# Where the denominators' matmuls stand in TensorE's order: one attention layer behind three graph products

## The chip, the cores and the metric

The kernel runs on one core of one Trainium2 chip. The metric is the device time of one execution in microseconds (us). The kernel before took 3127.83 us, the median of three runs (3127.15 to 3133.25). From here on PE is TensorE's matmuls, PEld its weight loads, DVE is VectorE, ACT is ScalarE, POOL is GpSimd and SP is SyncE, as the profile has them.

## The reference, cut to what matters

Four graph layers follow each other on 4096 nodes of 128 features, with a residual and a layer norm behind each. The first three (message passing with small networks, a gated unit, a two-way convolution) are products with the 4096 x 4096 adjacency matrix and are not touched. The fourth is masked attention with four heads of 32 features:

```
q, k, v = x Wq + bq, x Wk + bk, x Wv + bv             # per head: n x 32
attn    = q k^T / sqrt(32)                            # 4 x n x n
m       = max over the row's neighbours of attn
e       = exp(attn - m) where adj != 0, else 0
out     = (e v) / sum(e)                              # values' sums, denominators
x_r     = x Ws + bs
beta    = sigmoid([out, x_r, out - x_r] Wb)
result  = layernorm(x + beta x_r + (1 - beta) out)
```

So each row of queries needs its maximum first (one pass over all scores), and then exponentials, the values' sums `e v` and the denominators `sum(e)` (a second pass over the scores, transposed).

## The kernel before

The attention layer takes the last 1.27 ms. It works in 8 chunks `c` of 512 queries (chunks 1 to 6 in a loop). In a chunk, `body` goes over 32 tiles `t` of 128 keys. For each tile TensorE makes four scores, one for each head: `score` (L1036) adds the mask by a bf16 matmul (L1043) and the product of keys and queries (L1045), into one of two PSUM banks. ACT takes the exponential into `E` (L949). `sum_values` (L1048, matmuls at L1054) then adds tile `t - 1` to the values' sums: one 32-column matmul for each head, side by side in the array.

The denominators take two tiles at a time, a pair. POOL adds the exponentials of the two tiles in two halves (L882), and `count_pair` (L1059, matmuls at L1065) sums that over the partitions with a matrix of ones. It waits for `pair_added`, which POOL's second half sets. It stands in odd tiles: at `t = 2q + 3` for pair `q` of this chunk, and at `t = 1` for the last pair of the chunk before.

Between these stand the side matmuls, the work for the next chunk: its queries, and above all the first pass over its scores (L1010), 128 in a chunk with 3 "maximum" items and more. `side_order` (L747) gives up to 4 of them to an even tile and 6 to an odd one. They go in turn through 4 PSUM banks: a side matmul waits until DVE has read the one four before it (L996). DVE reads each one in order (L1170 for scores, 0.6 us), and in even tiles, ahead of that tile's sides, it makes two masks: `mask_t` (L1143) for a later tile of this chunk and `mask_q` (L1148) for the next chunk's rows. Behind the last score of a block of 128 queries, DVE also takes the row maxima (L1204 to L1207).

POOL's adding of a pair is held back until the masks of its even tile are made:

```
877: pool.wait_ge(exp_done, HEADS * (NT * c + 2 * q + 1) + 2 * hp + 2)
878: pool.wait_ge(summed, NT * c + 2 * q + 1)
880: pool.wait_ge(mask_t_ready, min(PAIRS * c + q + 3, PAIRS * NC))
881: pool.wait_ge(mask_q_ready, min(4 * (QT * (c + 1) + 1) + q + 2, 4 * NT))
```

So pair `q` is added during tile `2q + 2`, behind that tile's masks, and counted in tile `2q + 3`. The order in each engine is that of its program. In an odd tile TensorE's order is: scores 0 and 1, sides 0 and 1, score 2, side 2, score 3, the values' matmuls, sides 3 and 4, the denominators' matmuls, side 5.

Of the kernel before, what the change touches and what calls it, by code (L numbers as in the profile page):

```python
# [76 lines left out]
def graph_kernel(nc, x, adj, adj_t, weights, bias_cols, bias_rows, wq_rep, wk_rep, bq_rep, bk_rep,  # L77
                 wv, ws_perm, wb_cols, out):
    ctx = ExitStack()
    with ctx:  # L80
# [660 lines left out]
        def side_bank(c, j):  # L741


            first = {0: PREP, NC: FINISH}.get(c, 0) if isinstance(c, int) else 0
            return bank(SIDE_BANKS + (first + j) % SIDES)

        def side_order(with_prep, with_finish):  # L747


            order = [[] for _ in range(NT)]  # L750
            if with_prep:
                order[0] += [("x",)] + [("query", h) for h in range(HEADS)]
                order[XR_AT] += [("xr",)]
            if with_finish:
                order[LOGIT_AT] += [("logit",)]
                order[TURN_AT] += [("turn",)]
            if with_prep:
                rest = []
                for t in range(QT):
                    for u, (h, kc) in enumerate((h, kc) for h in range(HEADS) for kc in range(KC)):  # L760
                        rest.append(("score", t, h, kc))
                        if t > 0 and u == 7:
                            rest.append(("maximum", t - 1))
                t = 1
                while rest:

                    busy = {1: 2, DIVIDE_AT[0]: 2, LOGIT_AT: 1, MIX_AT: 2, XR_AT: 1, TURN_AT: 2, NORM_AT: 1}
                    count = (4 if t % 2 == 0 else 6) - busy.get(t, 0)
                    order[t] += rest[:count]
                    rest, t = rest[count:], t + 1  # L770
                assert t < NT
                order[t] += [("maximum", QT - 1)]
            return order

        def side_base(c):

            if isinstance(c, int) and c == 0:
                return PREP
            return (PREP - FINISH) + (PREP + FINISH) * c
# [14 lines left out]
        with nc.Block() as block:  # L794
# [175 lines left out]
            def _(pe):  # L970
# [58 lines left out]
                def sides(items, c, base, j):  # L1029
                    for item in items:  # L1030
                        chunk = c - 1 if item[0] in ("logit", "turn") else c + 1
                        side(item, chunk, base + j, side_bank(c, j))
                        j += 1
                    return j

                def score(c, t, h):  # L1036

                    if t == 0 and h == 0:
                        pe.wait_ge(queries_ready, c + 1)
                    if t % 2 == 0 and h == 0:  # L1040
                        pe.wait_ge(mask_t_ready, (NT // 2) * c + t // 2 + 1)
                    at_least(pe, exp_done, HEADS * (NT * c + t) + h - 1)
                    nc.tensor.matmul(bank(h % 2), ident_b[:, :], mask_t[:, (t // 2) % 2, t % 2, :],  # L1043
                                     start=True, stop=False)
                    nc.tensor.matmul(bank(h % 2), K[0:98, h, t * P:(t + 1) * P], QB[0:98, h, :],  # L1045
                                     start=False, stop=True).then_inc(scores_done, 1)

                def sum_values(c, t):  # L1048

                    pe.wait_ge(exp_done, HEADS * (NT * c + t + 1))  # L1050
                    if t == 0:
                        at_least(pe, sums_read, c)
                    for h in range(HEADS):
                        mm = nc.tensor.matmul(bank(OUT_BANK)[h * C:(h + 1) * C, :], values[:, t, h * C:(h + 1) * C],  # L1054
                                              E[:, exp_slot(t), h * CHUNK:(h + 1) * CHUNK],
                                              start=(t == 0), stop=(t == NT - 1))
                    mm.then_inc(summed, 1)

                def count_pair(c, q):  # L1059

                    pe.wait_ge(pair_added, 2 * (PAIRS * c + q + 1))
                    if q == 0:
                        at_least(pe, denoms_read, c)
                    for h in range(HEADS):
                        mm = nc.tensor.matmul(bank(DEN_BANK)[h * C:(h + 1) * C, :], ones[:, :],  # L1065
                                              E[:, q % 2, h * CHUNK:(h + 1) * CHUNK],
                                              start=(q == 0), stop=(q == PAIRS - 1))
                    mm.then_inc(counted, 1)

                def body(c, with_prep, with_finish):  # L1070

                    order = side_order(with_prep, with_finish)
                    j, base = 0, side_base(c)
                    for t in range(NT):
                        items = order[t]
                        if t == 0:
                            j = sides(items[0:1], c, base, j)
                            if with_finish:
                                sum_values(c - 1, NT - 1)
                            for h in range(HEADS):  # L1080
                                j = sides(items[1 + h:2 + h], c, base, j)
                                score(c, t, h)
                            continue
                        score(c, t, 0)
                        score(c, t, 1)
                        j = sides(items[0:2], c, base, j)
                        score(c, t, 2)
                        j = sides(items[2:3], c, base, j)
                        score(c, t, 3)
                        sum_values(c, t - 1)  # L1090
                        j = sides(items[3:5], c, base, j)

                        if t % 2 == 1 and t > 1:
                            count_pair(c, (t - 3) // 2)
                        elif t == 1 and with_finish:
                            count_pair(c - 1, PAIRS - 1)
                        j = sides(items[5:], c, base, j)

                pe.wait_ge(keys_split, HEADS * NC)
                pe.wait_ge(values_ready, NC)  # L1100
# [1 line left out]
                sides(prep, -1, 0, 0)  # L1102
                pe.wait_ge(setup_pool, 7 + NC)
                body(0, True, False)
                with pe.Fori(1, NC - 1) as c:
                    body(c, True, True)
                body(NC - 1, False, True)
                sum_values(NC - 1, NT - 1)
                count_pair(NC - 1, PAIRS - 1)
                base = side_base(NC - 1) + FINISH  # L1110
# [234 lines left out]
```

## Time and profile before

| | us |
|---|---|
| median of three runs | 3127.83 |
| the profiled execution's own time | 3127.81 |
| its span, first to last instruction | 3126.0 |
| PE busy | 2957.2 (95%) |
| DVE busy | 2453.2 (78%) |
| ACT busy | 1738.5 (56%) |
| POOL busy | 1450.8 (46%) |

A busy share is an average over four layers with different limits; what a change in the attention layer is worth has to be read there, that is from 1850 us on. Matmuls are pipelined, so an instruction's own duration says little: the distance between the starts of two groups says what the first one costs. A timeline row merges neighbouring instructions of one line (x8 are the 8 matmul records of one `sum_values` or `count_pair`), and a bracket at its end is the idle time of its engine before it and what ended that.

### The profile page before, as it was taken

How to read it: one execution, taken by the hardware profiler on the slowest of the kernel's cores; microseconds unless marked ns; L12 is line 12 of the kernel's file. 1: busy time of each engine (PE TensorE's matmuls, PEld its weight loads, DVE VectorE, ACT ScalarE, POOL GpSimd, SP SyncE). 2: the span in 40 equal slices, each digit the busy share in tenths (PEclk: the TensorE clock that was granted, in tenths of full speed). 3: DMA queues.
4: the chain of work that ended last, by engine and by line, in shares of the span. 5: the costliest groups of instructions: out<-in, count | busy, mean ns of one | idle time of the engine just before them, and what ended most of it. 6: DMA issues, size and time to landing. Idle time of an engine off the chain costs nothing. (4 is left out here: it accounts for less than half of the span.)

```text
span 3126.0 us, 41892 instructions
## 1 busy us (share of the span) xinstructions
PE 2957.2 (95%) x13414; PEld 1823.8 (58%) x13536; DVE 2453.2 (78%) x3700; ACT 1738.5 (56%) x1877; POOL 1450.8 (46%) x823
## 2 busy tenths in 40 slices
PE   7999999999999998989988889999999999999997
PEld 6788777787787776668876434333433333333432
DVE  6888887888888977788888987786868687777821
ACT  5676666666665665657654214544444444544464
POOL 4445544555564434345544105444444445454564
PEclk9999999999999999999999769999999999999998
DMA  9999999999988786779984233233323324232220
GB/s 358 354 348 342 335 342 326 342 341 339 346 331 308 282 302 243 253 276 359 355 293 170 74 109 120 99 109 108 112 96 105 115 82 139 82 126 94 80 76 24
DMA packets 134505, 679.72 MB, mean 217 GB/s; under 512 B 13088, under 2 KB 18592, under 8 KB 68768
## 3 DMA queue, kind: packets, MB, share of 16 engines
q1 hardware_dynamic: 132640, 675.33, 60.1%
q8 instruction: 125, 2.05, 0.3%
q10 hardware_dynamic: 1664, 1.72, 0.2%
q14 instruction: 76, 0.62, 0.1%
HBM read 674.90 MB, written 2.10 MB: 217 GB/s over the span
## 5 line engine op out<-in xcount | busy, mean ns | idle before, releaser
L550 DVE TENSOR_TENSOR adj_lo<-raw,adj_hi 128x2048 fp32r<-128x2048 f32 x512 | 1201.2, 2367 | 237.6 <-ACT adj_hi L370 233.4
L370 ACT ACTIVATE adj_hi<-raw 128x2048 fp32r<-128x2048 f32 x512 | 978.3, 1916 | 479.7 <-DMA raw<-adj_t_dram 307.3
L882 POOL TENSOR_TENSOR E<-E 128x1024 f32<-128x1024 f32 x256 | 603.5, 2377 | 743.0 <-DVE mask_q L1148 628.3
L949 ACT ACTIVATE E<-psum 128x512 f32<-128x512 f32 x1024 | 577.1, 596 | 579.5 <-PE psum L1045 520.3
L1170 DVE CUSTOM_DVE_ANT_0 masked<-psum,mask_q 128x512 bf16<-128x512 f32 x1024 | 658.2, 687 | 158.0 <-PE psum L1010 157.3
L450 PE MATMUL psum<-adj_hi,x_hi 128*128 128x512 f32 x2048 | 587.5, 409 | 37.3 <-POOL x_lo L333 20.6
L457 PE MATMUL psum<-adj_lo,x_hi 128*128 128x512 f32 x2048 | 557.5, 394 | 16.3 <-DVE adj_lo L550 16.0
L1045 PE MATMUL psum<-QB,K 98*128 98x512 f32 x1024 | 561.8, 584 | 2.1 <-ACT E L949 2.1
L453 PE MATMUL psum<-adj_hi,x_lo 128*128 128x512 f32 x2048 | 557.4, 395 | 2.6 <-issue 2.6
L450 PEld LDWEIGHTS psum<-adj_hi,x_hi 128*128 128x128 f32 x2048 | 387.8, 192 | 146.4 <-issue 38.0
L457 PEld LDWEIGHTS psum<-adj_lo,x_hi 128*128 128x128 f32 x2048 | 387.0, 190 | 107.1 <-DVE adj_lo L550 25.9
L1010 PE MATMUL psum<-K,QA 96*128 96x512 f32 x1024 | 427.1, 476 | 16.6 <-DVE QA L1162 7.4
L453 PEld LDWEIGHTS psum<-adj_hi,x_lo 128*128 128x128 f32 x2048 | 391.4, 191 | 87.0 <-issue 3.0
L1010 PEld LDWEIGHTS psum<-K,QA 96*128 96x128 f32 x1024 | 199.5, 201 | 296.2 <-DVE maxima L1170 236.9
L1043 PE MATMUL psum<-mask_t,ident_b 128*128 128x512 bf16 x902 | 352.4, 391 | 8.8 <-ACT E L949 8.8
L331 POOL CAST x_hi<-U 128x256 fp32r<-128x256 f32 x128 | 185.9, 1452 | 346.8 <-PE psum L457 345.2
L1043 PEld LDWEIGHTS psum<-mask_t,ident_b 128*128 128x128 bf16 x1024 | 99.6, 97 | 318.7 <-ACT E L949 174.2
L1054 PE MATMUL psum<-E,values 128*32 128x512 f32 x2048 | 275.8, 611 | 0.0
L331 POOL CAST x_hi<-V 128x256 fp32r<-128x256 f32 x96 | 126.2, 1315 | 285.5 <-PE psum L457 285.4
L333 POOL TENSOR_TENSOR x_lo<-U,x_hi 128x256 fp32r<-128x256 f32 x128 | 206.0, 1609 | 18.8 <-POOL x_hi L331 0.4
L1045 PEld LDWEIGHTS psum<-QB,K 98*128 98x128 f32 x1024 | 206.7, 202 | 11.0 <-issue 10.9
L333 POOL TENSOR_TENSOR x_lo<-V,x_hi 128x256 fp32r<-128x256 f32 x96 | 162.8, 1696 | 14.2 <-POOL x_hi L331 0.4
(139 smaller groups left out, 1818.7 us busy)
## 6 DMA issues: line engine op xcount, KB each, us to landing
raw<-adj_t_dram SPq DMA_DIRECT2D x448, 1024.0 KB, 7.0
raw<-adj_dram SPq DMA_DIRECT2D x64, 1024.0 KB, 6.9
raw_q<-adj_dram SPq DMA_DIRECT2D x128, 512.0 KB, 4.7
raw_t<-adj_t_dram SPq DMA_DIRECT2D x128, 512.0 KB, 3.7
out_dram<-y SPq DMA_DIRECT2D x8, 256.0 KB, 2.5
w_sb<-weights_dram ACTq DMA_DIRECT2D x1, 960.0 KB, 9.1
X<-x_dram SPq DMA_DIRECT2D x1, 256.0 KB, 3.0
rows<-bias_rows_dram ACTq DMA_DIRECT2D x3, 64.0 KB, 11.2
```

The costliest lines, as they stand in the source:

```text
L333: pool.tensor_tensor(x_lo[:, slots, :], source[:, n:n + 2, :], x_hi[:, slots, :].bitcast(F32), ALU.subtract)\
L370: act.activation(adj_hi[:, slot, :], raw[:, slot, :], ACT.Copy, **sums)\
L450: nc.tensor.matmul(accumulator(hs, b), x_hi[:, slot, :], adj_hi[:, slot, b * BANK:(b + 1) * BANK], start=first, stop=False)
L453: nc.tensor.matmul(accumulator(hs, b), x_lo[:, slot, :], adj_hi[:, slot, b * BANK:(b + 1) * BANK], start=False, stop=False)
L457: mm = nc.tensor.matmul(accumulator(hs, b), x_hi[:, slot, :], adj_lo[:, slot, b * BANK:(b + 1) * BANK], start=False, stop=final)
L550: nc.vector.tensor_tensor(adj_lo[:, slot, :], raw[:, slot, :], adj_hi[:, slot, :].bitcast(F32), ALU.subtract)\
L882: pool.tensor_tensor(E[:, q % 2, part_], E[:, q % 2, part_], E[:, 2 + q % 2, part_], ALU.add)\
L949: act.activation(E[:, exp_slot(t), h * CHUNK:(h + 1) * CHUNK], bank(h % 2), ACT.Exp)\
L1010: mm = nc.tensor.matmul(dst, QA[0:96, h, t * P:(t + 1) * P], K[0:96, h, kc * CHUNK:(kc + 1) * CHUNK], start=True, stop=True)
L1043: nc.tensor.matmul(bank(h % 2), ident_b[:, :], mask_t[:, (t // 2) % 2, t % 2, :], start=True, stop=False)
L1045: nc.tensor.matmul(bank(h % 2), K[0:98, h, t * P:(t + 1) * P], QB[0:98, h, :], start=False, stop=True).then_inc(scores_done, 1)
L1170: nc.vector.tensor_tensor_reduce(out=masked[:, j % 4, :], in0=src, in1=mask_q[:, t % 2, kc * CHUNK:(kc + 1) * CHUNK], scale=1.0, scalar=FLOOR,
```

## The change

In every tile behind the first of a chunk, `count_pair` is issued right behind `sum_values`; the sides 3 and 4, which stood between them, follow both, with side 5. Nothing else moves: DVE's, ACT's, POOL's and SP's programs are the same.

```diff
                         score(c, t, 3)
                         sum_values(c, t - 1)
-                        j = sides(items[3:5], c, base, j)
-
                         if t % 2 == 1 and t > 1:
                             count_pair(c, (t - 3) // 2)
                         elif t == 1 and with_finish:
                             count_pair(c - 1, PAIRS - 1)
-                        j = sides(items[5:], c, base, j)
+                        j = sides(items[3:], c, base, j)
```

## Rows read from the trace of the kernel before

**Rows 1.** The page: engines' busy time; chain that ended last; DMA issues.
```profile
PE 2957.2 (95%) x13414; PEld 1823.8 (58%) x13536; DVE 2453.2 (78%) x3700; ACT 1738.5 (56%) x1877; POOL 1450.8 (46%) x823
...
PE psum L1010 7%; PE psum L1045 7%; PE psum L1054 7%; PE psum L1043 6%; PE psum L1065 4%; DVE masked L1170 2%; POOL E L882 1%; PE psum L1005 1%; PE psum L981 1%; ACT E L949 1%; DVE mask_q L1148 1%; PE psum L1015 0%; DVE maxima L1170 0%; PE psum L1020 0%; DVE mask_t L1143 0%
...
raw_q<-adj_dram SPq DMA_DIRECT2D x128, 512.0 KB, 4.7
```
**Rows 2.** Busy time by stretch, chunk 2: engines, TensorE's granted clock, DMA, GB/s.
```profile
2177.00:2326.00 149.00, 145.21 (x753) 58.82 (x767) 119.69 (x331) 72.06 (x126) 73.62 (x33) 1.00 0.32 110
```
**Rows 3.** Timeline, tiles 21 and 22 of chunk 1: start, length, engine, line.
```profile
2113.47 1.06 PE L1054 MATMUL psum<-E,values 128*32 128x512 f32 x8
...
2114.46 0.73 PE L1010 MATMUL psum<-K,QA 96*128 96x512 f32 x2
2115.01 0.69 DVE L1170 CUSTOM_DVE_ANT_0 masked<-psum,mask_q 128x512 bf16<-128x512 f32 x1 [0.90 <-PE psum L1010]
...
2115.13 1.07 PE L1065 MATMUL psum<-E,ones 128*32 128x512 f32 x8
...
2116.12 0.50 PE L1010 MATMUL psum<-K,QA 96*128 96x512 f32 x1
...
2116.51 0.59 PE L1045 MATMUL psum<-QB,K 98*128 98x512 f32 x1
2116.66 0.69 DVE L1170 CUSTOM_DVE_ANT_0 masked<-psum,mask_q 128x512 bf16<-128x512 f32 x1 [0.34 <-PE psum L1010]
...
2117.28 0.69 DVE L1143 TENSOR_SCALAR mask_t<-raw_t 128x1024 bf16<-128x1024 f32 x1
...
2117.88 0.69 DVE L1148 TENSOR_SCALAR mask_q<-raw_q 128x1024 bf16<-128x1024 f32 x1
...
2118.74 4.71 POOL L882 TENSOR_TENSOR E<-E 128x1024 f32<-128x1024 f32 x2 [4.93 <-DVE mask_q L1148]
...
2123.11 1.06 PE L1054 MATMUL psum<-E,values 128*32 128x512 f32 x8
```
**Rows 4.** Timeline of chunk 2, tile 29, with no side between the two groups.
```profile
2315.25 1.07 PE L1054 MATMUL psum<-E,values 128*32 128x512 f32 x8
...
2316.13 1.04 PE L1065 MATMUL psum<-E,ones 128*32 128x512 f32 x8
...
2317.14 0.58 PE L1045 MATMUL psum<-QB,K 98*128 98x512 f32 x1
```
**Rows 5.** Timeline of chunk 2, tile 5: pair sum, values, count.
```profile
2193.07 4.70 POOL L882 TENSOR_TENSOR E<-E 128x1024 f32<-128x1024 f32 x2 [7.15 <-DVE mask_q L1148]
...
2195.18 1.06 PE L1054 MATMUL psum<-E,values 128*32 128x512 f32 x8
...
2197.83 1.06 PE L1065 MATMUL psum<-E,ones 128*32 128x512 f32 x8 [0.92 <-POOL E L882]
```
**Rows 6.** Timeline of chunk 2: pair sum and count of tile 3; pair sum of tile 29.
```profile
2180.65 4.72 POOL L882 TENSOR_TENSOR E<-E 128x1024 f32<-128x1024 f32 x2 [14.18 <-DVE mask_q L1148]
...
2187.75 1.07 PE L1065 MATMUL psum<-E,ones 128*32 128x512 f32 x8
...
2311.08 4.71 POOL L882 TENSOR_TENSOR E<-E 128x1024 f32<-128x1024 f32 x2 [4.93 <-DVE mask_q L1148]
```
**Rows 7.** Timeline, DVE: row maxima in tile 22 (chunk 1) and tile 15 (chunk 2).
```profile
2121.17 2.30 DVE L1207 SCALAR_TENSOR_TENSOR spread<-row_max,spread 128x4 f32<-128x4 f32 x1
...
2250.20 0.19 DVE L1204 TENSOR_REDUCE row_max<-maxima 128x4 f32<-128x32 f32 x1
...
2250.78 0.69 DVE L1170 CUSTOM_DVE_ANT_0 masked<-psum,mask_q 128x512 bf16<-128x512 f32 x1
```
**Rows 8.** Timeline, PE at the boundary of chunks 2 and 3.
```profile
2327.69 0.66 PE L1001 MATMUL psum<-ident,xc 128*128 128x128 f32 x4 [2.81 <-issue]
```
**Rows 9.** Timeline, chunk 0, tile 5: pair sum and count.
```profile
1874.76 4.71 POOL L882 TENSOR_TENSOR E<-E 128x1024 f32<-128x1024 f32 x2 [4.35 <-DVE mask_q L1148]
...
1880.21 1.06 PE L1065 MATMUL psum<-E,ones 128*32 128x512 f32 x8
```

## The prediction

> **What bounds the kernel now.** I read the page first, for what fills the end; then the busy time of the stretch that the change touches, because a share over the whole span mixes four layers; and then the timeline of single pairs. The page shows PE busy for 95% of the span, and a chain that ended last whose largest shares lie on PE's attention lines [rows 1]. In tiles 1 to 31 of chunk 2, PE is busy for 145.2 of 149 us at the full granted clock, DVE for 119.7, POOL for 73.6 and ACT for 72.1 [rows 2]. So PE sets the pace, DVE has a fifth of its time left and POOL half. The reader is to see in the timeline why that half is less than it looks: POOL's 4.7 us for a pair start behind DVE's masks and have to end ahead of the count, in each pair anew.
>
> A pair without anything special lasts 9.64 us, from one odd tile's values' matmuls to the next odd tile's (2113.47 to 2123.11) [rows 3]. I call S the start of the values' matmuls in an odd tile, C that of the count, E the first score product of the next tile, and Z the end of POOL's second half. Then C - S = 2115.13 - 2113.47 = 1.66, E - C = 2116.51 - 2115.13 = 1.38, E - S = 3.04 [rows 3].
>
> **Part 1, on PE alone: a gain.** In tile 29 no side stands between the two groups and none behind: C - S = 2316.13 - 2315.25 = 0.88, and the next score product comes 2317.14 - 2316.13 = 1.01 behind the count [rows 4]. So one side behind a count costs 1.38 - 1.01 = 0.37, and two sides between the groups cost 1.66 - 0.88 = 0.78. What a second and a third side behind a count cost, no row shows: I take 0.23 us, by which a row of two sides is longer than a row of one (0.73 against 0.50) [rows 3]; with the whole 0.37 each it would be 0.28 more. So E - C becomes 1.38 + 2 x 0.23 = 1.84, and E - S becomes 0.88 + 1.84 = 2.72: 0.32 less. Odd tiles with sides on both ends are 3 to 27, 13 in a chunk, in the 7 chunks that prepare another one: 91 x 0.32 = 29.1 us. Tile 1 has one side between the groups and none behind: 1.66 - 0.23 + 1.01 = 2.44 becomes 0.88 + 1.38 = 2.26, 0.2 in 6 chunks, 1.2 us. PE alone would gain 30 us. The last chunk has no such sides.
>
> The Trainium skill says under "Key Properties" of "TensorEngine Tiling (Array Packing)" that a change of the tiling mode, not of the tile alone, drains TensorE. The 32-column groups and the full-width sides are two modes, the trace's 0.78 against 2 x 0.23 for the same two sides agrees, and by that rule alone the time would be that of the first rival below.
>
> **Part 2, the wait that comes earlier.** The count needs Z, and is asked for 0.78 us sooner behind S. In tile 3 of chunk 2 there is room: Z = 2180.65 + 4.72 = 2185.37, C = 2187.75 [rows 6]. In tile 5 there is none: Z = 2193.07 + 4.70 = 2197.77, C = 2197.83, and PE stood idle for 0.92 us [rows 5]. So a count can follow Z by 0.06; I use 0.05. The margins C - Z of the 13 odd tiles 5 to 29 of chunk 2, the first and the last of which are these 0.06 and 2316.13 - 2315.79 = 0.34 [rows 4 to 6], read in order: 0.05, 0.31, 0.75, 1.14, 0.05, 1.17, 0.05, 1.29, 1.32, 1.74, 1.18, 1.32, 0.34. Five of them, ahead of tile 29 where nothing moves, are under 0.78, so there PE would wait, and behind the waiting count now stand three sides and the next tile's scores, in PE's order.
>
> **Part 3, the loop.** That wait comes back. A side behind the count starts 0.99 after C (2116.12), DVE takes it up 0.54 later (2116.66), and needs 0.62 to the mask (2117.28); the masks follow, POOL starts at 2118.74 and ends at 2123.45 [rows 3]. From C to the next Z that is 8.32 us. Before, side 5 alone is in this path: sides 3 and 4 are read while PE counts (from 2115.01) [rows 3]. Now all three come behind the count. PE delivers them every 0.23, DVE reads one each 0.61 to 0.62, so the masks, and with them POOL's start, come 2 x 0.615 = 1.23 later behind C. Nothing hides that: DVE is waiting when side 5 comes (its 0.34 idle) [rows 3], and waits more with sides 3 and 4 withheld. The loop becomes 8.32 + 1.23 + 0.05 = 9.60. PE's own way round would be 9.64 - 0.32 = 9.32. So in an ordinary pair the 0.32 are lost in the wait, down to 0.04; and wherever the loop carries more DVE work (divide, row maxima, mixing, the norm: the pairs with small margins), it costs.
>
> The sum for chunks 1 to 5: tile 1 and tile 3 run ahead by 0.2 and 0.78, so C of tile 3 is 0.99 early. Every later count follows Z, and each loop grows by 1.28 less its old margin: for tile 5 by 1.23, to +0.24, and for the 12 loops on to tile 29 by 12 x 1.28 less the other 12 margins (10.66), 4.70. Four loops differ. In tile 15 the row maxima stand between the reads of sides 4 and 5 (2250.20, 2250.78) [rows 7] and join the path: before, they held side 5 back by 0.26 of their 0.6, so 0.34 more. Sides of another kind are in the path of tiles 9 and 17: -0.13 and +0.10. In tile 22 DVE's row maxima are held for 2.30 us until POOL ends (2123.47 against 2123.45) [rows 3, 7], and DVE is then full up to the masks, so Z of tile 25 follows Z of tile 23: 1.74 - 1.18 = 0.56 in place of 0.10, +0.46. Together 0.24 + 4.70 + 0.77 = 5.7 us later at tile 29, and nothing gives it back: PE paces the chunk's end, with its own 2.81 us of issue there [rows 8].
>
> Chunk 0 has no finishing work of an earlier one, and so larger margins: 0.75 in tile 5 (1874.76 + 4.71 against 1880.21) [rows 9], 13.89 in the 12 behind it. It ends at -0.78 + 0.54 + 1.47 + 0.90 (the differing loops, without tile 9's) + 0.76 (tile 9, where PE's own way is the later) = 2.9. Chunk 6 makes no query mask from its tile 20 on; its last margins are 0.5 longer, PE's own way takes over and it ends at 4.6. Chunk 7 has no change. Sum: 2.9 + 5 x 5.7 + 4.6 = 36.0 us.
>
> The profiled execution took 3127.81, 1.8 us more than its span of 3126.0 and the same as the median 3127.83; I predict 3127.8 + 36 = 3164 us.
>
> **What lies beside the path.** ACT's exponentials follow the scores and it is busy for half the time. Loads of mask data are issued when a mask is made, one buffer ahead of use; with 4.7 us to land [rows 1] against a pair of 9.6 they stay hidden, and would show as idle DVE before a mask otherwise. In tile 9 PE may find DVE behind with the side banks by some 0.6 us; the count waits longer there anyhow.
>
> **The rivals.**
> First, faster: the count's earlier place costs no wait, because POOL's sums are ready, and PE keeps the 30 us: 3097. It decides where Z lies under S + 0.88 everywhere; seven of the margins ahead of tile 29 are for it, five against, and the loop of 9.60 against 9.32 most of all. 7%.
> Second, about the same: the counts wait for Z, but Z stays where it is against S, since the masks don't move. Then tiles 5, 13 and 17 lose 0.46, 0.46 and 0.67 (the three sides behind the wait), tile 7 loses 0.2, and the other nine gain some 0.33 each: -1.2 us for a chunk, 3120. For it speaks DVE's idle fifth; against it that DVE's order puts the masks behind side 5. With part of the move it ends within 0.2%. 8%.
> Third, slower by more: three sides at 0.37 and a loop with 0.15 us more in each of 84 turns (a count that follows Z by 0.2): 36 + 13, 3177. It is the forecast with another size, and within its range.
>
> **How the numbers follow.** The forecast, the loop with POOL's late sums, has 85%; its own range is 3144 to 3182: 0.2 us less or 0.2 more for each of the 84 loops would be 17 us, and the rest is for the turns that differ. The range 3138 to 3182 leaves out the first two rivals and little more. Of this kernel 0.2% (6.3 us) can be told from no change. Slower by more than that: nearly all of the forecast's share, 84%. Within: 6%, from the second rival with part of the move. Faster: 10%, the first rival and the rest of the second.
>
> **What would show it.** In the changed profile: C - S of 0.88 in tile 3 (part 1); three sides behind the count and E - C of 1.84; in nearly every tile from 5 to 27 an idle PE before the count that ends 0.05 behind POOL's second half (part 2); 9.55 us from C to the next Z in an ordinary pair, of which 4.7 are POOL's (part 3); ordinary pairs of 9.60 us; chunks 1 to 5 longer by 5.7. A pair of 9.32 would make part 3 wrong, and with it the sign; a Z that doesn't move against S, the second rival.

## The result, and the profile after

The changed kernel took 3176.63 us (median of four runs, 3171.19 to 3181.14) against 3128.52 for the kernel before (its median with a fourth run): a ratio of 1.015, with an interval of 1.0131 to 1.017. That is 48 us slower where 36 were forecast.

The profiled execution took 3181.14 us, with a span of 3179.4. The page of the profile after, its engines' busy time and the chain that ended last (compare [rows 1]):

```profile
PE 2969.5 (93%) x13536; PEld 1836.4 (58%) x13536; DVE 2448.7 (77%) x3700; ACT 1739.6 (55%) x1877; POOL 1435.8 (45%) x823
...
POOL E L882 5%; PE psum L1010 4%; PE psum L1054 4%; PE psum L1043 4%; PE psum L1065 4%; PE psum L1045 4%; DVE masked L1168 3%; DVE mask_q L1146 1%; ACT E L949 1%; PE psum L1005 1%; PE psum L981 1%; DVE maxima L1168 1%; DVE mask_t L1141 0%; DVE QA L1179 0%; PE psum L1015 0%
```

No engine has more to do: PE's 122 more records are ones that the trace of the kernel before lacks (its weight loads, PEld, number 13536 in both). What is new is in the chain: POOL's adding, 1% of it before, has become its largest part, and DVE's reads and masks stand in it too. (DVE's lines moved up by two: L1168 is the read, L1141 and L1146 are the masks.) The idle time of PE ahead of the counts, by line, first the kernel before and then the changed one (columns: busy us, mean ns, idle us before, releaser):

```profile
L1065 PE MATMUL psum<-E,ones 128*32 128x512 f32 x1024 | 136.1, 604 | 16.5 <-POOL E L882 15.9
```
```profile
L1065 PE MATMUL psum<-E,ones 128*32 128x512 f32 x1024 | 138.9, 615 | 52.4 <-POOL E L882 48.6
```

An ordinary pair of the changed kernel, tiles 21 to 23 of chunk 2, in the timeline (compare [rows 3]):

```profile
2299.70 1.06 PE L1065 MATMUL psum<-E,ones 128*32 128x512 f32 x8
2300.70 0.97 PE L1010 MATMUL psum<-K,QA 96*128 96x512 f32 x3
2301.23 0.69 DVE L1168 CUSTOM_DVE_ANT_0 masked<-psum,mask_q 128x512 bf16<-128x512 f32 x1 [2.06 <-PE psum L1010]
...
2301.85 0.69 DVE L1168 CUSTOM_DVE_ANT_0 masked<-psum,mask_q 128x512 bf16<-128x512 f32 x1
...
2302.46 0.69 DVE L1168 CUSTOM_DVE_ANT_0 masked<-psum,mask_q 128x512 bf16<-128x512 f32 x1
...
2303.07 0.69 DVE L1141 TENSOR_SCALAR mask_t<-raw_t 128x1024 bf16<-128x1024 f32 x1
...
2304.53 4.71 POOL L882 TENSOR_TENSOR E<-E 128x1024 f32<-128x1024 f32 x2 [4.88 <-DVE mask_q L1146]
...
2308.13 1.06 PE L1054 MATMUL psum<-E,values 128*32 128x512 f32 x8
...
2309.30 0.16 PEld L1065 LDWEIGHTS psum<-E,ones 128*32 128x32 f32 x8 [1.01 <-POOL E L882]
2309.30 1.06 PE L1065 MATMUL psum<-E,ones 128*32 128x512 f32 x8
```

Read it in a circle. The count starts at 2299.70; three sides follow 1.00 later; DVE, idle for 2.06 us until then, reads the three back to back and reaches the mask at 2303.07, which is 3.37 behind the count where it was 2.15 [rows 3]. POOL starts behind the masks and ends at 2309.24, 9.54 behind the count. The next count starts 0.06 later, and 1.17 behind its values' matmuls where 0.88 was free. From count to count it is 9.60 us.

Then the part that the forecast did not have. Tile 5 of chunk 2, the timeline of PE and POOL (compare [rows 5]), and the busy time by stretch around it (columns after the stretch's length: PE, PEld, DVE, ACT, POOL, granted clock, DMA share, GB/s):

```profile
2209.29 4.67 POOL L882 TENSOR_TENSOR E<-E 128x1024 f32<-128x1024 f32 x2 [6.51 <-DVE mask_q L1146]
...
2210.67 1.06 PE L1054 MATMUL psum<-E,values 128*32 128x512 f32 x8
...
2214.02 1.69 PE L1065 MATMUL psum<-E,ones 128*32 128x512 f32 x8 [2.28 <-POOL E L882]
...
2215.64 1.65 PE L1010 MATMUL psum<-K,QA 96*128 96x512 f32 x3
...
2217.18 0.85 PE L1045 MATMUL psum<-QB,K 98*128 98x512 f32 x1
```
```profile
2210.00:2214.00 4.00, 1.74 (x11) 0.36 (x10) 3.12 (x9) 1.19 (x2) 3.97 (x2) 1.00 0.74 254
2214.00:2218.00 4.00, 3.98 (x15) 1.49 (x15) 1.53 (x5) 0.00 (x0) 0.00 (x0) 0.57 0.01 4
2218.00:2222.00 4.00, 4.00 (x23) 1.76 (x21) 3.97 (x10) 2.28 (x4) 1.24 (x1) 1.00 0.18 35
```

PE stood idle for 2.28 us. Behind that the granted clock is 0.57 over 4 us, near the lower of its two levels, 1.2 GHz, and then full again. The count's eight records take 1.69 instead of 1.06, the sides follow 1.62 behind it instead of 1.00, and E - C is 2217.18 - 2214.02 = 3.16 instead of 1.84. The clock falls in the same way behind tile 5 in chunks 1 to 6 and behind tile 13 in chunks 3 to 6 (0.72 over 6 us in each), and not behind tile 13 in chunks 1 and 2.

### The profile page after: what moved, and what is told of

It is laid out like the page before. It is cut to its first block and busy times, and to the rows that moved or that the text cites. A ratio compares the mean times of both kernels' runs of the same rounds, so it can differ in the third digit from the quotient of the medians.

```text
span 3179.4 us, 42014 instructions
## 1 busy us (share of the span) xinstructions
PE 2969.5 (93%) x13536; PEld 1836.4 (58%) x13536; DVE 2448.7 (77%) x3700; ACT 1739.6 (55%) x1877; POOL 1435.8 (45%) x823
## 5 line engine op out<-in xcount | busy, mean ns | idle before, releaser
L1168 DVE CUSTOM_DVE_ANT_0 masked<-psum,mask_q 128x512 bf16<-128x512 f32 x1024 | 649.8, 686 | 211.3 <-PE psum L1010 208.9
L1010 PE MATMUL psum<-K,QA 96*128 96x512 f32 x1024 | 415.7, 477 | 20.2 <-DVE maxima L1168 9.4
L1043 PE MATMUL psum<-mask_t,ident_b 128*128 128x512 bf16 x1024 | 404.3, 395 | 10.7 <-ACT E L949 10.7
L331 POOL CAST x_hi<-U 128x256 fp32r<-128x256 f32 x128 | 170.3, 1331 | 368.4 <-PE psum L457 367.0
L1065 PE MATMUL psum<-E,ones 128*32 128x512 f32 x1024 | 138.9, 615 | 52.4 <-POOL E L882 48.6
```

Source lines behind the costliest of these rows:

```text
L1010: mm = nc.tensor.matmul(dst, QA[0:96, h, t * P:(t + 1) * P], K[0:96, h, kc * CHUNK:(kc + 1) * CHUNK], start=True, stop=True)
L1168: nc.vector.tensor_tensor_reduce(out=masked[:, j % 4, :], in0=src, in1=mask_q[:, t % 2, kc * CHUNK:(kc + 1) * CHUNK], scale=1.0, scalar=FLOOR,
```

## The experiments

All of them are variants of the changed kernel; the ratios are to the kernel before.

**Sides 3 and 4 ahead of both groups.** This keeps the new neighbourhood and takes the two sides from behind the count.

```diff
+                        if t % 2 == 1:
+                            j = sides(items[3:5], c, base, j)
                         sum_values(c, t - 1)
...
-                        j = sides(items[3:], c, base, j)
+                        j = sides(items[5 if t % 2 == 1 else 3:], c, base, j)
```

> Sides 3 and 4 go ahead of the values' matmuls, and the count still stands right behind these. PE's matmuls and their changes of form are those of the changed kernel; only side 5 is left behind the count. The loop (sides behind the count hold back DVE's masks and so POOL's pair sum): from the count to the next end of POOL's sum 8.32 us in an ordinary pair instead of 9.55, no idle PE ahead of the count there, pairs of 9.32; tiles 5, 13 and 17 still wait, as long as in the kernel before. 91 x 0.32 us less than before: about 3098. Rival, the adjacency itself (counting right behind the values is what costs, wherever the sides stand): no better than the changed kernel, 3165 to 3180.

Measured: 3114.24 us against 3129.92, a ratio of 0.9958 (0.9936 to 0.9979). PE's timeline of an ordinary pair, the counts of tiles 19 and 21 of chunk 2 at the two ends:

```profile
2257.73 1.04 PE L1065 MATMUL psum<-E,ones 128*32 128x512 f32 x8
...
2267.04 1.04 PE L1065 MATMUL psum<-E,ones 128*32 128x512 f32 x8
```

A pair has 9.3 us, and the end of POOL's sum comes 8.3 behind the count, as expected: it isn't the neighbourhood that costs, it is what stands behind the count. The time is not the 3098 of the expectation, and that was my sum: the loops into tiles 5, 13 and 17 are POOL's and DVE's and keep their length (10.06 into tile 5, 10.08 before), so they gain nothing, and the pair with the row maxima of tile 22 got longer, 10.90 from count to count instead of 10.05. There the values' matmuls now stand behind sides 3 and 4, and PE waits 0.96 us for DVE to empty their banks: DVE's last operation on the row maxima is held for 2.30 us, until POOL's sum ends (2275.36 against 2275.34).

**DVE's masks ahead of its reads of sides 3 to 5.** TensorE's order is that of the changed kernel; only DVE's changes. `masks` makes both masks of an even tile, as the lines that it replaces did.

```diff
...
+                        if t % 2 == 1 and 3 <= t < NT - 1:
+                            j = sides(order[t][:3], c, base, j)
+                            at_least(dve, side_read, base + j - 1)
+                            masks(c, t + 1, with_prep)
+                            j = sides(order[t][3:], c, base, j)
...
```

> TensorE's order as in the changed kernel, three sides behind the count; DVE makes the next even tile's masks ahead of its reads of sides 3 to 5 instead of behind them. The loop: POOL starts some 3 us behind the values' matmuls and is done before the next count asks, so no count waits, tiles 5, 13 and 17 included; ordinary pairs of 9.32; 30 us less than before for the matmuls and up to 16 for the waits that the kernel before had: 3083 to 3098, and some of it lost where DVE's mixing and dividing now meet POOL's sums. Rival, the plain wait (PE loses its time by three sides that stand in its own order behind a late count, and the masks have no part in it): POOL ends where it ended against the values' matmuls, and the time stays within 3160 to 3185.

Measured: 3126.86 us, a ratio of 0.9996 (0.9983 to 1.0008). PE's idle time ahead of the counts:

```profile
L1065 PE MATMUL psum<-E,ones 128*32 128x512 f32 x1024 | 136.5, 605 | 3.4 <-POOL E L882 3.4
```

With the same order on TensorE, 49 us of waiting and the whole loss are gone, and ordinary pairs take 9.28 us. So the plain wait is refuted: the masks' place behind the three reads is what makes POOL late. The gain of 30 to 45 us did not come, for a reason near to one that I had named and priced at little: I had DVE's mixing and dividing meet POOL's sums, and it is its row maxima that do. In tile 16 of chunk 2 two small operations on the row maxima, on 128 x 4 elements, took 1.11 and 2.29 us; they end with POOL's first and second half (2246.27 and 2248.62), and with POOL idle they took 0.17 each. In tile 8 one of them took 2.20; the reciprocal of the dividing took 0.95 us with POOL adding and without. DVE then falls behind and PE waits for its reads, 0.87 and 1.14 us in tile 16 and 1.50 in tile 8. The pair around tile 16 has 12.47 us instead of 9.67, that around tile 8 12.54 instead of 11.28. A part of the former is the clock: behind PE's two waits it is 0.57 over 4 us, and the count stands 1.71 behind the values' matmuls instead of 0.88.

```profile
2243.91 4.71 POOL L882 TENSOR_TENSOR E<-E 128x1024 f32<-128x1024 f32 x2 [3.33 <-DVE mask_q L1146]
...
2245.21 1.11 DVE L1203 TENSOR_SCALAR spread<-row_max 128x4 fp32r<-128x4 f32 x1
...
2246.35 2.29 DVE L1205 SCALAR_TENSOR_TENSOR spread<-row_max,spread 128x4 f32<-128x4 f32 x1
```

**POOL adds half of each pair.** The denominators of the second and the fourth head leave out every other tile.

```diff
-                            part_ = slice(2 * hp * CHUNK, 2 * (hp + 1) * CHUNK)
+                            less = slice(2 * hp * CHUNK, (2 * hp + 1) * CHUNK)
...
-                            pool.tensor_tensor(E[:, q % 2, part_], E[:, q % 2, part_], E[:, 2 + q % 2, part_], ALU.add)\
+                            pool.tensor_tensor(E[:, q % 2, less], E[:, q % 2, less], E[:, 2 + q % 2, less], ALU.add)\
```

> The changed kernel, but POOL adds half of each pair's columns (one head of two), so a pair's sum takes about 2.4 us instead of 4.7 and the denominators leave out what isn't added. The loop: 9.55 - 2.35 = 7.2 us from count to the next end of the sum, under PE's own 9.32, so hardly any count waits: 3083 to 3098. Rival, the cost is in DVE's later reads (PE waits for side banks, not for POOL): no change, 3165 to 3180.

Measured: 3088.53 us, a ratio of 0.987 (0.9846 to 0.9894). Count and next sum of an ordinary pair of chunk 2:

```profile
2266.20 1.04 PE L1065 MATMUL psum<-E,ones 128*32 128x512 f32 x8
...
2271.00 2.52 POOL L882 TENSOR_TENSOR E<-E 128x512 f32<-128x512 f32 x2 [6.76 <-DVE mask_q L1146]
```

From the count to the end of the next sum it is 7.32 us, the pair takes 9.28, and PE waits ahead of counts for 2.5 us in all. DVE's late reads are the same as in the changed kernel (the mask 3.34 behind the count, 3.37 there), and without a slow POOL behind them they cost nothing. The loop needs both halves.

**POOL without its two waits for the masks.**

```diff
-                            pool.wait_ge(mask_t_ready, min(PAIRS * c + q + 3, PAIRS * NC))
-                            pool.wait_ge(mask_q_ready, min(4 * (QT * (c + 1) + 1) + q + 2, 4 * NT))
```

> The changed kernel without POOL's two waits for the masks: a pair is added as soon as its exponentials and the values' matmuls are done. The loop is open: POOL starts about 1 us behind the values' matmuls and ends some 5.7 behind them, no count waits, and PE's 30 us come through, 3083 to 3098, unless POOL's sums and DVE's masks now hold each other up: with each pair's masks up to 2.3 us late DVE is nearly full, and the time is 3100 to 3140. Rival, the plain wait: it also gets rid of the late sums, so the same; the rival that the adjacency costs by itself: 3160 or more.

Measured: 3232.62 us, a ratio of 1.0322 (1.0293 to 1.035), worse than any range that I gave. The counts wait for 3.2 us in all, so that part held. What is new is in the masks, as this timeline of chunk 2, tiles 19 and 20, shows:

```profile
2305.99 4.72 POOL L880 TENSOR_TENSOR E<-E 128x1024 f32<-128x1024 f32 x2 [5.28 <-PE psum L1052]
...
2308.98 2.28 DVE L1139 TENSOR_SCALAR mask_t<-raw_t 128x1024 bf16<-128x1024 f32 x1
2311.18 0.68 DVE L1144 TENSOR_SCALAR mask_q<-raw_q 128x1024 bf16<-128x1024 f32 x1
```

A mask of 0.69 us takes 2.28 when it meets POOL's adding: it ends 0.55 behind POOL's 2310.71. The Trainium skill says under "Who interferes with whom" of "SBUF — State Buffer" that VectorE in its modes with two ports and GpSimd take one shared pair of ports in turn, for the whole instruction; the trace agrees, 2.28 us against 0.69. An ordinary pair takes 10.0 us, where the loop had 9.60, and the pair into tile 9 of chunk 2 14.62 instead of 11.78. The clock falls here too (0.61 over 4 us behind tile 15 of chunk 2), and how much of the 56 us over the changed kernel is the masks' and how much the clock's is open. So POOL's waits for the masks also keep the two engines apart, and opening the loop at this place costs more than the loop.

**PE kept busy in the longest waits.** Eight matmuls without a use ahead of the count in tiles 5 and 13, into the bank that side 3 overwrites.

```diff
+                        if t in (5, 13) and with_finish and with_prep:
+                            at_least(pe, side_read, base + j + 1 - SIDES)
+                            for _ in range(8):
+                                nc.tensor.matmul(side_bank(c, j), K[0:96, 0, 0:P], K[0:96, 0, 0:CHUNK],
+                                                 start=True, stop=True)
```

> The changed kernel with eight idle-time matmuls (96 rows, 512 columns, 0.23 us each, into the bank that side 3 writes next) ahead of the count in tiles 5 and 13 of chunks 1 to 6, where PE stood idle for about 2.4 us; they fit into that wait. Theory (behind the longest waits the granted clock fell to half, and that is what the forecast left out): the clock stays at full speed in tiles 5 and 13, E - C of tile 5 falls from 2.6 to 3.4 us to 1.84, the waits themselves stay, and the time is about 9 us under the changed kernel: 3163 to 3170. Rival (the three sides behind that count wait for DVE or for their banks): E - C of tile 5 stays at 2.6 or more and the time at 3172 to 3182.

Measured: 3156.51 us, a ratio of 1.0095 (1.0074 to 1.0116) against 1.0131 to 1.017 for the changed kernel: 33 us over the kernel before instead of 48, some 15 us less, for more work. Tile 5 of chunk 2, timeline and then busy time by stretch:

```profile
2203.36 2.11 PE L1094 MATMUL psum<-K 96*128 96x512 f32 x8
...
2205.77 1.06 PE L1065 MATMUL psum<-E,ones 128*32 128x512 f32 x8 [0.30 <-POOL E L882]
...
2207.61 0.59 PE L1045 MATMUL psum<-QB,K 98*128 98x512 f32 x1
```
```profile
2202.00:2206.00 4.00, 3.70 (x22) 1.76 (x25) 2.82 (x9) 0.99 (x2) 3.71 (x2) 1.00 0.63 226
2206.00:2210.00 4.00, 4.00 (x22) 1.90 (x14) 2.70 (x7) 1.45 (x3) 0.00 (x0) 1.00 0.00 0
```

The count still waits for POOL (it stands 3.41 behind the values' matmuls), the clock stays at 1.00, and E - C is 1.84. So the three sides behind that count waited neither for DVE nor for a bank. It was more than the 9 us expected. The rest is at the chunk boundaries: in the two profiled executions the distances from the count of tile 3 to that of tile 29, summed over the chunks, differ by 8.8 us, and those from tile 29 to the next chunk's tile 3 by 10.0 (these two executions are further apart than the medians). At the one of chunks 2 and 3 the granted clock is 0.83 over 10 us in the kernel before and in the changed one, and 1.00 here; it falls at four of the five inner boundaries before, at all five in the changed kernel and at one here. Why it holds there too is open.

**The change in tiles 19 to 27 alone.**

```diff
+                        between = 3 if t >= 19 else 5
+                        j = sides(items[3:between], c, base, j)
...
-                        j = sides(items[3:], c, base, j)
+                        j = sides(items[between:], c, base, j)
```

> The change in tiles 19 to 27 alone; in all the others sides 3 and 4 stay between the two groups. The loop: in these ordinary pairs 9.60 us in place of 9.64, so the time of the kernel before within 0.1%: 3125 to 3133. Rival (each changed tile costs about the same, 48 us over 91 tiles): 5 tiles of 13, 18 us more, about 3148.

Measured: 3120.38 us, a single run, beside a median of 3123.49 (3119.67 to 3130.42) for the kernel before. That is below the range that I gave, but the profiled execution is already 5.67 us ahead of that of the kernel before at the first count, which the edit doesn't reach. From tile 3 to tile 29 chunk 2 takes 0.14 us more than in the kernel before; an ordinary changed pair takes 9.60 us from count to count, an unchanged one 9.64. The loss isn't spread over the tiles; these five neither gain nor lose.

**One side behind the count instead of two.**

```diff
                         sum_values(c, t - 1)
+                        j = sides(items[3:4], c, base, j)
...
-                        j = sides(items[3:], c, base, j)
+                        j = sides(items[4:], c, base, j)
```

> Side 3 between the two groups, sides 4 and 5 behind the count: one DVE read more behind the count than before, not two. The loop: from the count to the next end of POOL's sum 8.32 + 0.61 = 8.93 us in an ordinary pair, 8.98 with the hand-over, under PE's 9.64, so ordinary pairs take 9.64 as before and only tiles 5, 7, 13 and 17 lose: some 2.5 us for a chunk, 3145. Rival (the wait depends on the count's place alone, not on how many sides stand behind it): 9.55 us from count to sum's end, and about 3160.

Measured: 3147.08 us, a single run. Count and sum of an ordinary pair of chunk 2:

```profile
2281.12 1.06 PE L1065 MATMUL psum<-E,ones 128*32 128x512 f32 x8
...
2285.34 4.71 POOL L882 TENSOR_TENSOR E<-E 128x1024 f32<-128x1024 f32 x2 [4.92 <-DVE mask_q L1147]
```

The sum ends 2290.05 - 2281.12 = 8.93 behind the count. So it is 8.32, 8.93 and 9.54 for none, one and two reads more behind the count: 0.61 for each.

That the time is near the 3145 expected is in part luck. It is 24 us over that session's 3123.49, where 17 over 3128 were meant, and the clock, which the expectation did not have, adds to it: it falls behind tile 13 in chunks 1 to 4 and behind tile 5 in chunk 4, where PE had waited for 1.84 to 1.86 and 1.55 us. Behind tile 13 of chunk 2, busy time by stretch:

```profile
2239.00:2243.00 4.00, 3.94 (x18) 2.02 (x19) 2.41 (x6) 1.05 (x2) 0.01 (x1) 0.71 0.01 4
```

From tile 3 to tile 29 chunks 5 and 6, where it held, take 3.6 and 3.5 us more than in the kernel before, and chunks 1 to 4 5.1 to 6.3.

**Both cures together.** Sides 3 and 4 ahead, and the masks early except for tiles 8 and 16.

```diff
+                        if t % 2 == 1:
+                            j = sides(items[3:5], c, base, j)
                         sum_values(c, t - 1)
...
-                        j = sides(items[3:], c, base, j)
+                        j = sides(items[5 if t % 2 == 1 else 3:], c, base, j)
...
+                    early = [t for t in range(4, NT, 2) if t not in (DIVIDE_AT[-1], NORM_AT)]
...
+                        if t % 2 == 1 and t + 1 in early:
+                            j = sides(order[t][:3], c, base, j)
+                            at_least(dve, side_read, base + j - 1)
+                            masks(c, t + 1, with_prep)
+                            j = sides(order[t][3:], c, base, j)
```

> Sides 3 and 4 ahead of the values' matmuls, and DVE makes the masks of each even tile from 4 on ahead of its reads of sides 3 to 5 of the odd tile before, except for tiles 8 and 16, where the two runs before showed DVE's dividing and norm to meet POOL's sums. The loop: 9.3 us in ordinary pairs, tile 5 8.7 (10.06 with the sides first alone), tile 23 9.3 (10.90), tile 13 10.6, tiles 9 and 17 as with the sides first: 3.3 us for a chunk under the kernel with the sides first, about 3093. Rival (what DVE's masks gain by coming early it gives back by meeting POOL in the other tiles too): 3110 to 3125.

Measured: 3087.05 us against 3123.49, a ratio of 0.9881 (0.9863 to 0.99): 36 us faster than the kernel before, and the fastest of all. The counts of tiles 21 and 23 of chunk 2:

```profile
2259.51 1.04 PE L1065 MATMUL psum<-E,ones 128*32 128x512 f32 x8
...
2268.82 1.04 PE L1065 MATMUL psum<-E,ones 128*32 128x512 f32 x8
```

Ordinary pairs take 9.31 to 9.33 us, the pair into tile 5 8.88, that into tile 23 9.31, and PE waits ahead of counts for 4.3 us in all. The pairs into tiles 5 and 13 were taken too low by 0.2 and 0.3.

## Why the prediction was right, and where it was short

**Part 1, PE alone.** C - S is 0.88 in tile 3 and E - C 1.82 to 1.86 behind three ordinary sides, as worked out (2.0 in tiles 9 and 17, where one of the sides is of another kind, and 2.24 in tile 23 of chunk 2, where the three take 1.36 instead of 0.97). PE's own 0.32 for a pair is real: with the masks early, where TensorE has the changed kernel's order and no count waits, ordinary pairs take 9.28 instead of 9.64. The rule of the Trainium skill ("Key Properties" of "TensorEngine Tiling (Array Packing)") that a change of tiling mode drains TensorE agrees with that, and by itself it gives the wrong sign for this change all the same.

**Part 2, the earlier wait.** In chunk 2, all odd tiles from 5 to 29 but tile 15 have the count 0.05 to 0.06 behind POOL's second half. The hand-over of 0.05 was right.

**Part 3, the loop.** 9.54 to 9.55 us to the next end of the sum, 9.60 from count to count, against 9.55 and 9.60 forecast. The loops with more DVE work came out near the forecast too: into tile 17 11.27 in chunk 2 (9.67 before, 11.34 by the forecast's terms), into tile 25 10.40 (9.85 before, 10.41 by them).

**The sum, and the term that it lacked.** Summed over a chunk, the forecast has the distance from the count of tile 3 to that of tile 29 grow by 0.99 + 5.7 = 6.7 us. In chunk 2 it was 2316.13 - 2187.75 = 128.38 before [rows 4, 6]. The same two counts in the changed kernel, and then with PE kept busy:

```profile
2202.77 1.04 PE L1065 MATMUL psum<-E,ones 128*32 128x512 f32 x8
...
2338.89 1.07 PE L1065 MATMUL psum<-E,ones 128*32 128x512 f32 x8 [0.31 <-POOL E L882]
```
```profile
2194.47 1.04 PE L1065 MATMUL psum<-E,ones 128*32 128x512 f32 x8
...
2329.76 1.07 PE L1065 MATMUL psum<-E,ones 128*32 128x512 f32 x8 [0.30 <-POOL E L882]
```

136.12 and 135.29: 7.7 more and 6.9 more. With the clock held up the forecast's 6.7 stands to 0.2; what is on top in the changed kernel is the clock. That is the step that the forecast lacked: it took PE's durations from rows at full clock and never asked what a wait of more than 2 us does to the matmuls behind it, although the kernel before shows the clock fall at the chunk boundary, behind the 2.81 us of [rows 8]. In chunks 3 to 6, where tile 13 joins, it can cost more: in chunk 5 the same distance grew by 9.5.

Most of the 12 us between 36 and 48 is this term, not all. In the profiled execution, from the first count of the layer on, the growth is 48.3 us where the forecast has 36.8. The distances from tile 3 to tile 29 of all chunks grew by 52.5 us, by 43.7 with PE kept busy, and by 42.8 in the forecast: 8.8 are the clock's, and the loops are short by 0.9. The last 1.8 are at the boundaries, where the changed kernel gets back 4.1 us instead of 5.9; 1.6 of them lie at that of chunks 4 and 5, where the granted clock is 1.00 over 14 us in the kernel before and 0.88 here.

So that the time lies in the range is in part luck. The 18 us above 3164 were meant for slower loops and for the turns that differ, and the clock used 9 of them. That the third rival's 3177 is the measured time is chance.

Of the profiled execution's own 53.4 us of span, 5.8 lie ahead of the attention layer, which the change does not reach: its first count stands at 1876.13, 4.98 later than before (1871.15), where it should be 0.78 earlier. Single executions of one kernel differ by as much (3171 to 3181 here), so that part is not put down to the change.

**The rivals.** The first, a gain of 30 us, would have needed POOL's sums ready everywhere; half the adding nearly meets that condition, and the time is then 41 us under the kernel before (3088.53 against 3129.92), the 30 and most of that kernel's own 16 us of waiting; with the whole sums it wasn't met. How the old order does with half the adding no run shows. The second, a wait without feedback, falls with the trace of the changed kernel, where POOL's end moved from 8.32 to 9.54 behind the count, and with the masks made early. The third, dearer sides and a slower hand-over, is not what made the loss larger: the sides were as in the forecast, and a count still follows POOL by 0.05 to 0.06.

## What to carry to other kernels

A count or a sum that asks for another engine's result sooner is worth what the loop behind it allows, so follow the loop once round: here count, sides, DVE's reads, masks, POOL, count. Each instruction that moves behind a waiting one moves in front of everything that its reader does next; price that in the reader's time for each (0.61 us here), not in the mover's. And where a new wait makes the matrix engine idle for some microseconds, look what the granted clock did behind the idle times that the kernel already has.

## What the runs showed of the hardware

PE's granted clock fell behind single waits of some 2.3 us in tile 5 (0.57 of full speed in the 4 us behind it), and stayed at 1.00 behind the 0.92 and 1.20 us that these tiles cost before. It did not fall behind every wait of that length: tile 13's is as long in chunks 1 and 2 and the clock held. And it fell behind shorter ones: in the kernel with one side behind the count, behind 1.84 to 1.86 us in four chunks of six and behind 1.55 in one. What decides between them is open. Eight useless matmuls in the wait were enough to keep it up.

Operations of DVE on 128 x 4 elements took up to 2.30 us instead of 0.17 when POOL was adding, and a mask of 128 x 1024 2.28 instead of 0.69; a reciprocal of 128 x 128 elements took 0.95 either way. How long such an operation is held depends on where in POOL's 2.4 us it comes, so moving work between engines changed durations of operations that were not moved.
